# Row norms of a six-stage decoder kernel: ScalarE square root and VectorE reciprocal in place of GpSimd's power, and GpSimd's constants after the norm

## The diff under test

The power on GpSimd goes. ScalarE takes the square root of rstd when the variances are there, and VectorE inverts it before it applies the norm. GpSimd waits for normed, that is until xn is written, before it goes on in its stage. A dummy square root (root_table) stands where ScalarE would otherwise come to a norm with another table: at the start of mesa and at the ends of tern, clus and perc. In clus and perc, root_scalar stands ahead of all other work of ScalarE. The one other power on GpSimd, in warp for the context rows (77x2), stays.

```diff
--- before.py
+++ after.py
@@ -54,7 +54,7 @@
     def __init__(self, nc, ctx):
         self.nc, self.stack, self.sems = nc, ctx, {}
         self.renewed = {}
-        self.norms = self.rstds = self.turns = self.reads = self.rows = self.outs = 0
+        self.norms = self.rstds = self.roots = self.turns = self.reads = self.rows = self.outs = 0
 
     def xT_count(self):
 
@@ -106,17 +106,28 @@
         ins = dve.tensor_scalar(m.rstd[:, :], m.meanvar[:, :, 1], EPS, None, ALU.add)
     ins.then_inc(m.sem("variance_ready"), 1)
     dve.wait_ge(m.sem("rstd_ready"), m.norms)
+    own(dve.reciprocal(m.rstd[:, :], m.rstd[:, :]))
     for g in range(G):
         ins = dve.tensor_scalar(out[:, g, :], src[:, g, :], m.meanvar[:, g, 0:1], m.rstd[:, g:g + 1],
                                 ALU.subtract, ALU.mult)
     return ins
 
 
-def rstd_gpsimd(pool, own, m):
+def root_scalar(act, m):
+
+    m.roots += 1
+    act.wait_ge(m.sem("variance_ready"), m.roots)
+    act.activation(m.rstd[:, :], m.rstd[:, :], ACT.Sqrt).then_inc(m.sem("rstd_ready"), 1)
+
+
+def root_table(act, own, m):
+    own(act.activation(m.root[:, 0:1], m.eps[:, 0:1], ACT.Sqrt))
+
+
+def norm_left_alone(pool, own, m):
 
     m.rstds += 1
-    pool.wait_ge(m.sem("variance_ready"), m.rstds)
-    pool.tensor_tensor(m.rstd[:, :], m.rstd[:, :], m.minus_half[:, :], ALU.pow).then_inc(m.sem("rstd_ready"), 1)
+    pool.wait_ge(m.sem("normed"), m.rstds)
 
 
 def turn_tokens(pe, m, banks):
@@ -169,7 +180,7 @@
 
 def mesa_gpsimd(pool, own, m):
     A = m.A
-    rstd_gpsimd(pool, own, m)
+    norm_left_alone(pool, own, m)
 
     own(pool.memset(A["window"], 0.0))
     own(pool.tensor_copy(A["window"][:, (G - 1) * H:G * H], m.blk8[:, 0::DH]))
@@ -353,6 +364,9 @@
 
 def mesa_scalar(act, own, m):
     A, bank = m.A, m.bank
+    act.wait_ge(m.sem("constants_made"), 1)
+    root_table(act, own, m)
+    root_scalar(act, m)
     read_turned(act, m, (0, 1))
     n = 0
 
@@ -2265,6 +2286,8 @@
                 ring(A["latT"][:, 0:N])
             if k < GB and more:
                 exps(GB * (n + 1) + k)
+        if not more:
+            root_table(act, own, m)
         if n % XH == XH - 1:
             act.wait_ge(s("perc_weighed"), CHUNKS * (n + 1))
             act.activation(A["outT"], bank[6 + n // XH], ACT.Identity, bias=m.fold_bias[:, XH:XH + 1]).then_inc(s("perc_out_read"), 1)
@@ -2674,6 +2698,7 @@
     m.delta_rep = m.sb("delta_rep", [P, 1])
     m.ctx = m.sb("ctx", [CTX, B, D])
     m.minus_half = m.sb("minus_half", [P, G])
+    m.root = m.sb("root", [P, 1])
     m.norm_w, m.tiny, m.eps = m.sb("norm_w", [P, 1]), m.sb("tiny", [P, 1]), m.sb("eps", [P, 1])
 
 
@@ -2725,7 +2750,7 @@
            ("moe_sorted", (SLOTS, ROW)), ("moe_base", (T, D))]
 STAGE_LIST = [Stage(MESA, mesa_tensor, mesa_scalar, mesa_vector, mesa_gpsimd, mesa_sync),
               Stage(WARP, warp_tensor, warp_scalar, warp_vector, warp_gpsimd, warp_sync),
-              Stage(TERN, tern_tensor, tern_scalar, tern_vector, rstd_gpsimd),
+              Stage(TERN, tern_tensor, tern_scalar, tern_vector, norm_left_alone),
               Stage(CLUS, clus_tensor, clus_scalar, clus_vector, clus_gpsimd, clus_sync),
               Stage(PERC, perc_tensor, perc_scalar, perc_vector, perc_gpsimd, perc_sync),
               Stage(MOE, moe_tensor, moe_scalar, moe_vector, moe_gpsimd, moe_sync, ahead=1, early=moe_ahead_gpsimd)]
```

## The program it belongs to

```python
def _layernorm(x, axis=-1, eps=1e-05):
    m = jnp.mean(x, axis=axis, keepdims=True)
    v = jnp.var(x, axis=axis, keepdims=True)
    return (x - m) / jnp.sqrt(v + eps)

x = x + _L0_attn_ref(_layernorm(x), ...)             # stage 1, mesa: linear attention with a solve of 8x8 systems
x = x + _L0_xattn_ref(ctx_1024, _layernorm(x))       # stage 2, warp: alignment by dynamic time warping
x = x + _L0_ffn_ref(_layernorm(x), ...)              # stage 3, tern: feed-forward with ternary weights
x = x + _L1_attn_ref(_layernorm(x), ...)             # stage 4, clus: attention over clustered queries
x = x + _L1_xattn_ref(ctx_1024, _layernorm(x), ...)  # stage 5, perc: cross attention to latents (norms its input again)
x = x + _L1_ffn_ref(_layernorm(x), ...)              # stage 6, moe: shared expert and the best of 8 experts
```

## The kernel as it stood

| | |
|---|---|
| time, median of 3 runs | 1258.14 us (1255.28 to 1258.21) |
| profiled execution: its own time, and its span | 1258.62 us, 1256.1 us |
| busy share of the span: TensorE, VectorE, ScalarE, GpSimd | 67%, 69%, 34%, 12% |
| chain that ended last, by engine: TensorE, VectorE, ScalarE, GpSimd | 41%, 38%, 8%, 3% |
| variances done in the six stages, at | 7.50, 180.32, 336.43, 381.87, 922.75, 1154.55 us |
| stretch 920 to 934 us (perc opens) | TensorE busy 10.48 us of 14.00, granted clock 0.88 |
| stretch 379 to 401 us (clus opens) | granted clock 0.50 |

### Profiler output for the unedited kernel

The page is one execution under the profiler, slowest core; times in us unless marked ns, Lnnn a source line. Parts: engine busy times, 40 slices in busy tenths (PEclk is TensorE's granted clock), DMA queues, the critical chain, the costliest instruction groups (busy, mean ns, idle before and its releaser), DMA issues.

```text
span 1256.1 us, 16422 instructions
## 1 busy us (share of the span) xinstructions
PE 845.0 (67%) x5686; PEld 532.4 (42%) x5699; DVE 864.4 (69%) x2126; ACT 425.3 (34%) x910; POOL 145.6 (12%) x185
## 2 busy tenths in 40 slices
PE   5700836003253678787887766899879999996887
PEld 3400324001222378777777634222234555553555
DVE  4899965875673498999999989788454454543322
ACT  3400003000031233434444344277735455553122
POOL 6000320000007370000000010000010000000363
PEclk9955887555555778999999865699989999998889
DMA  4000002010000031000000142000072000000120
GB/s 134 1 0 0 0 4 23 6 26 15 1 0 1 1 84 18 0 0 0 0 0 0 14 70 63 8 10 7 7 222 36 1 1 1 1 1 1 28 61 12
DMA packets 37392, 26.94 MB, mean 21 GB/s; under 512 B 13353, under 2 KB 33257, under 8 KB 37165
## 3 DMA queue, kind: packets, MB, share of 16 engines
q1 hardware_dynamic: 36124, 24.73, 9.0%
q0 software_dynamic: 1216, 1.59, 0.5%
HBM read 17.55 MB, written 5.73 MB: 19 GB/s over the span
## 4 chain that ended last, share of the span: by engine, by line
PE 41%; DVE 38%; issue 8%; ACT 8%; POOL 3%; DMA 2%; POOLq 0%; DVEq 0%; ACTq 0%; another core or an unknown queue 0%; SPq 0%
PE banks L2157 5%; PE banks L1299 4%; DVE arena L1433 4%; DVE arena L1423 3%; PE banks L2189 2%; PE banks L1790 2%; DVE arena L471 2%; DVE arena L775 2%; PE banks L2486 2%; PE banks L1279 2%; PE banks L1717 2%; PE banks L2199 2%; PE banks L1773 2%; ACT arena L2220 2%; DVE arena L774 1%
## 5 line engine op out<-in xcount | busy, mean ns | idle before, releaser
L1299 PE MATMUL banks<-arena 128*128 128x100 f32 x1408 | 183.0, 289 | 21.3 <-ACT arena L1388 21.3
L1299 PEld LDWEIGHTS banks<-arena 128*128 128x128 f32 x1408 | 172.1, 202 | 25.7 <-ACT arena L1388 13.2
L2286 DVE TENSOR_REDUCE arena<-banks 128x1 f32<-128x589 f32 x64 | 49.4, 772 | 101.7 <-PE banks L2158 101.7
L1433 DVE TENSOR_TENSOR_SCAN arena<-arena 128x400 f32<-128x400 f32 x88 | 89.5, 1017 | 3.0
L1966 DVE TENSOR_REDUCE arena<-banks 128x2 f32<-128x1024 f32 x64 | 75.6, 1221 | 16.8 <-PE banks L1717 16.8
L119 POOL TENSOR_TENSOR rstd<-rstd,minus_half 128x8 f32<-128x8 f32 x6 | 9.9, 1653 | 627.1 <-DVE rstd L106 295.9
L1905 ACT ACTIVATE arena<-banks 128x512 f32<-128x512 f32 x128 | 67.1, 603 | 24.7 <-PE banks L1773 18.0
L1348 ACT ACTIVATE arena<-banks 128x400 f32<-128x400 f32 x88 | 44.4, 504 | 84.6 <-PE banks L1299 84.1
L2157 PE MATMUL banks<-arena 128*128 128x512 f32 x128 | 67.2, 607 | 5.9 <-ACT arena L2220 5.9
L2247 ACT ACTIVATE arena<-banks,arena 128x589 f32<-128x589 f32 x64 | 48.1, 752 | 63.5 <-DVE arena L2287 61.4
L2220 ACT ACTIVATE arena<-banks 128x512 f32<-128x512 f32 (+1 forms) x102 | 59.8, 589 | 25.7 <-PE banks L2134 13.9
(11 more groups left out here) (492 smaller groups left out, 1780.9 us busy)
## 6 DMA issues: line engine op xcount, KB each, us to landing
w_m<-in_L_ffn_W_dram SPq DMA_DIRECT2D x2, 2048.0 KB, 11.4
arena<-in_L_ffn_W_dram SPq DMA_DIRECT2D x8, 256.0 KB, 6.0
clus_parts<-arena SPq DMA_DIRECT2D x1, 1536.0 KB, 5.2
w_m<-clus_parts SPq DMA_DIRECT2D x12, 128.0 KB
arena<-clus_parts SPq DMA_DIRECT2D x12, 128.0 KB
w_xWkv<-in_L_xattn_Wkv_dram SPq DMA_DIRECT2D x1, 1024.0 KB
arena<-w_m SPq DMA_DIRECT2D x2, 512.0 KB
arena<-moe_sorted SPq DMA_DIRECT2D x1, 967.5 KB, 5.7
```

The lines of the kernel that those rows point to most:

```text
L1299: ins = pe.matmul(out[:, four * 4 * CL:(four + 1) * 4 * CL], code[:, 2 * four + late, t], spread[:, p.b, 2 * four + late, :], start=True, ...
L1433: dve.tensor_tensor_scan(floor[:, g % 2], A["restart"], dist[:, g % 2], 0.0, ALU.add, ALU.min).then_inc(s("means_floor"), 1)
L2286: own(dve.tensor_reduce(A["max"][:, u:u + 1], flat[u % 2], AX.X, ALU.max))
```

## Forecast, written ahead of the run

The prediction took each stage's opening norm to hold up everything else, except in clus, where TensorE waits for constants. Its terms -3.6 -3.6 -1.2 -1.2 +1.1 -0.7 +1.0 +0.5 gave -7.7 us, so 1250.5 us, range 1247.5 to 1255.

## Measured

New time over old: 0.9933, so faster.

The changed kernel took 1247.76 us in the median of 6 runs (1244.94 to 1251.60), against 1257.21 us for the kernel before (6 runs, 1255.28 to 1258.21). The ratio is 0.9933, 95% interval 0.9909 to 0.9957, which is 8.4 us less. The ratio is not that of the two medians, which lie 9.4 us apart: the six times of the changed kernel fall into two groups, at 1244.94 to 1245.92 and at 1249.60 to 1251.60 us. The profiled execution took 1245.92 us, with a span of 1243.0 us, and is of the shorter group; its span is 13.1 us shorter than that of before.

What follows compares the result with a forecast made beforehand.

Steps and rivals of the forecast that it cites:

- The wait for the root: At each stage's opening norm: the 1.84 us wait becomes about 0.65 with handovers, so each norm gives 1.2 us.
- GpSimd's fills stretch the norm's eight operations: In mesa and warp: 4.52 and 4.62 us beside fills, 2.14 without in tern; holding fills back gives 2.4 each.
- Clus loses 1.1 us because its constants come later: Fourth stage: TensorE waits for GpSimd's constants, which now begin after the eight operations, at 384.8 instead of 383.77; +1.1 us.
- Perc gains 0.7 at its norm and pays 1.0 and 0.5 for tables: Fifth stage: -0.7 us at the norm, +1.0 for a load before the first exponential, +0.5 for load and root at its end.
- Stages three and six, 1.2 each: In tern and moe: the norm's faster root alone gives 1.2 us in each stage.
- The clock as the way in which the gain could be lost: Perc opening: TensorE's clock rises later, 10.48 us of matmul become 18.4, giving 8 us back; same 0.16, slower 0.04.

## Looking back

### Why the prediction was right

The forecast was 1250.5 us from a base of 1258.14, which is 7.7 us or 0.6% less. The change took 0.67% off (ratio 0.9933, interval 0.9909 to 0.9957), 1247.76 us in the median and 1249.73 us in a second set of runs, inside the range of 1247.5 to 1255. The whole interval lies below 1, so the kernel is faster, for which the chance was put at 0.80, but by less than 1%; by a bar of 2% it would count as the same. The main cause of the gain is that the layer norm now holds its stage up for less: by about 3.5 us in each of the first two stages and 1.3 us in the third. Of two profiled executions of the changed kernel, the second (span 1249.1 us) had the same clock as the kernel before in two stretches where the first (1243.0) had a higher one, and is the one to compare. It is 7.0 us shorter than before, stage by stage 3.5, 3.6, 1.3, -1.0, -0.3 and 0.0, where 3.6, 3.6, 1.2, -1.1, -0.8 and 1.2 were forecast.

- **The wait for the root, 1.2 us less in each norm: right.** From the variances to the first of the norm's eight operations it was 1.80 to 1.99 us with GpSimd's power (1.65 us for 128x8 elements) and is 0.57 us, forecast at 0.65, with ScalarE's root (0.21) and VectorE's reciprocal (0.20). With the new root alone, and GpSimd's fills not held back, the kernel took 1249.02 us (ratio 0.9938).

- **GpSimd's fills stretch the norm's eight operations, 2.4 us each in mesa and warp: right.** They took 4.52 and 4.62 us and now take 2.14. That the fills cause it is shown from both sides: with the power kept and only the fills held back they took 2.14, with the new root and the fills let go they took 4.50 and 4.61. In warp of the kernel before, the third of the eight operations took 2.65 us instead of 0.35 and ended at 185.32, just behind GpSimd's fill of 64x2944, which ran from 182.65 to 185.24. The Trainium skill says in "SBUF — State Buffer", section "Who interferes with whom", that tensor_scalar can run in a mode that needs the port pair shared with GpSimd, and that whoever issues first keeps the pair for a whole instruction. The trace agrees in the length of that one operation; no run here shows the mode itself. The fills end about 1 us later in warp than before, and as the stage still gained 3.6 us, their readers had the room that was forecast.

- **Clus loses 1.1 us because its constants come later: right in sign, 0.8 us at TensorE's start.** The constants begin 2.77 us after the variances, forecast at 2.95, where it was 1.90. There TensorE waits for GpSimd's masks and not for xn. The shorter norm only lengthened TensorE's idle time, from 9.34 to 14.33 us, and it started 0.8 us later after the stage's first operation. With the clus fills alone begun at the root, TensorE started 2.4 us sooner than in the changed kernel and the median fell from 1249.73 to 1247.93 us.

- **Perc gains 0.7 at its norm and pays 1.0 and 0.5 for tables: each term somewhat off, the sum near by some luck.** In the second profile of the changed kernel TensorE's first scores start 9.40 us after the stage's first statistics operation (10.77 before), which is 1.4 gained. The forecast had taken 0.5 off for ScalarE's delayed first reads, and they cost TensorE nothing there. From there to TensorE's next scores it was 5.80 us and is 7.08: the whole 1.28 us of the table load in front of the first exponential lies on the path. The table load and dummy root at the end cost about 0.35 together. Net +0.3 us in that profile (231.79 to 232.11) and +1.0 in the first, against +0.8 predicted.

- **Stages three and six, 1.2 each: right in tern** (45.44 to 44.17 and 44.18 us), **not in moe.** In moe the norm is 1.27 us shorter in both profiles, but the stage was 1.9 us shorter in one (104.1 to 102.2) and as long as before in the other (104.1). The granted clock over its first 20 us was 0.57 before and in the second, 0.66 in the first. So at a like clock the norm's gain was all given back, which the forecast put at nothing; that the clock is the cause is read from these windows and was not tried.

- **The clock as the way in which the gain could be lost: right as to what varies, wrong as to place and size.** The prediction named 8 us, lost as perc opens. There the first profile of the changed kernel did get less (0.66 over 8 us, 0.79 before), and it cost about 0.7 us of the norm's gain. Elsewhere it went either way: the two profiled executions of the changed kernel had spans of 1243.0 and 1249.1 us with norms alike to 0.02 us; one got a granted clock of 0.99 and the other 0.75 in the same stretch of clus.

What stays open in part is why the single parts gained more than their rows. By the ratios, holding back the fills alone should give 2.5 us and gave 5.8 (0.9954); the root alone should give 5.1 and gave 7.8 (0.9938), though 5.1 is just at the edge of its interval; together they gave 8.3 to 8.4, not the sum of 13.6. By the profiles the surplus lies in stretches that no norm touches and where the granted clock differs: with the fills alone held back 2.3 us in the last part of clus (0.99 against 0.76 before) and 1.3 us in moe (0.66 against 0.57). The changed kernel's executions with a mean granted clock of 0.827 to 0.829 took 1244.94 to 1245.92 us, those with 0.822 to 0.825 took 1248.28 to 1251.60, with a median of 1250.6, which is 7.0 us below the 1257.62 of the kernel before. Of the 25 executions of the changed kernel and its variants 8 had 0.827 or more; of the 10 of the kernel before beside the variants none had more than 0.825. So part of the 8.4 us may be that the changed kernels meet the better clock more often. Ten executions are too few to show it, and nothing was run to find out why it should be so.

### What to carry to other kernels

Where one engine waits for a small operation on another, count three things: the operation, the two handovers, and what the helping engine does next beside the engine that waited. In each of two stages here, a few fills that seemed to hold up nobody cost more (2.4 us) than the slow power did (1.2 us). Before fills are held back, ask for each stage who waits for the fills: where TensorE waits for them longer than for the norm, as in clus, hold back nothing. A function that needs another table can cost two loads, one to get there and one to return (9 loads in the kernel before, 12 in the changed one); place both where ScalarE idles, as in tern, and look at what it reads for TensorE just then.

### What the runs showed of the hardware

- A table load took 1.28 us each time, with the next function 0.01 us behind it where that one waited for nothing else; before the first exponential of perc all of it reached TensorE (5.80 to 7.08 us between two groups of its matmuls).
- Eight VectorE operations of 128x128 took 2.14 us alone and 4.50 to 4.90 us beside GpSimd's large fills, with the same operands; in perc, beside small ones, 2.25 us.
- The granted clock fell and rose at other places of the program in each execution: in clus it stood at 0.99 in one and at 0.75 in another execution of one kernel, over 15 us at the same place, with TensorE busy 12.70 and 13.23 us of it. Levels were 0.5 and 1.0 (1.2 and 2.4 GHz). The spread of the changed kernel's times, 1244.94 to 1251.60 us, is nearly as large as the gain, so the account of the change had to be made by stages.
